# Second attention of a vision tower: one stream set ahead of the other, with the norm, router and expert choice of stream 0 placed among the last units of stream 1

**Profile.** How to read it: one execution, slowest core, us unless ns; L and a number is a source line. 1 busy time by engine, 2 the same in 40 slices (tenths; PEclk the granted TensorE clock), 3 DMA queues, 4 the chain that set the end, 5 groups by cost and what they waited for, 6 DMA issues and landing times.

```text
span 982.5 us, 16189 instructions
## 1 busy us (share of the span) xinstructions
PE 882.8 (90%) x5438; PEld 624.7 (64%) x5438; DVE 770.2 (78%) x1728; ACT 519.8 (53%) x1630; POOL 221.6 (23%) x257
## 2 busy tenths in 40 slices
PE   3988898999998899799989889889998988988998
PEld 2666456777666545687766555477875654557786
DVE  7778776999668777699956887679996688758986
ACT  5724775544472477544447157654446435764444
POOL 8045001222105400122200630022220143011222
PEclk9999997999989999899989999979999899998999
DMA  5000000000100000000010000000000000000000
GB/s 185 2 1 0 1 1 1 1 2 13 37 1 1 0 2 0 1 2 1 13 37 2 1 1 1 1 0 2 6 8 13 2 0 1 1 1 1 1 14 13
DMA packets 11602, 9.11 MB, mean 9 GB/s; under 512 B 9856, under 2 KB 10112, under 8 KB 11520
## 3 DMA queue, kind: packets, MB, share of 16 engines
q1 hardware_dynamic: 11520, 8.08, 3.0%
HBM read 5.72 MB, written 2.36 MB: 8 GB/s over the span
## 4 chain that ended last, share of the span: by engine, by line
PE 66%; DVE 25%; ACT 5%; issue 3%; POOL 1%; DMA 0%; DVEq 0%
PE PS L1453 10%; PE PS L1440 5%; PE PS L1444 5%; PE PS L1445 4%; PE PS L1316 4%; PE PS L1441 4%; DVE km L933 3%; PE PS L1348 3%; PE PS L1331 2%; PE PS L1182 2%; PE PS L1206 2%; PE PS L1151 2%; PE PS L1193 2%; DVE t L871 2%; DVE t L885 2%
## 5 line engine op out<-in xcount | busy, mean ns | idle before, releaser
L724 ACT ACTIVATE sg<-PS 128x384 f32<-128x384 f32 x264 | 129.2, 491 | 166.0 <-PE PS L1441 160.9
L1090 DVE TENSOR_TENSOR tg<-sg,PS 128x384 f32<-128x384 f32 x264 | 143.3, 548 | 14.1 <-ACT sg L724 10.5
L507 POOL TENSOR_TENSOR km<-tg,km 128x384 f32<-128x384 f32 x88 | 89.0, 1011 | 286.6 <-DVE tg L1090 232.7
L1099 DVE TENSOR_TENSOR km<-tg,km 128x384 f32<-128x384 f32 x176 | 124.5, 707 | 9.8 <-ACT km L718 3.9
L1453 PE MATMUL PS<-km,w2t 128*64 128x192 f32 x1056 | 105.3, 335 | 2.5 <-DVE km L1099 2.5
L666 ACT ACTIVATE t<-PS,ex 128x128 f32<-128x128 f32 x256 | 90.3, 372 | 30.8 <-DVE ex L944 30.8
L1440 PE MATMUL PS<-xs,w1h 128*128 128x384 f32 x264 | 102.0, 386 | 0.0
L1444 PE MATMUL PS<-xs,w3h 128*128 128x384 f32 x264 | 95.2, 361 | 2.3 <-DVE tg L1090 2.3
L1441 PE MATMUL PS<-xs,w1l 128*128 128x384 f32 x264 | 90.9, 344 | 0.0
L1445 PE MATMUL PS<-xs,w3l 128*128 128x384 f32 x264 | 90.8, 344 | 0.0
L1453 PEld LDWEIGHTS PS<-km,w2t 128*64 128x64 f32 x1056 | 68.0, 136 | 31.5 <-issue 21.0
(11 more groups left out here) (202 smaller groups left out, 1912.4 us busy)
## 6 DMA issues: line engine op xcount, KB each, us to landing
img<-in_x_dram SPq DMA_DIRECT2D x8, 288.0 KB, 3.9
out_dram<-ot SPq DMA_DIRECT2D x16, 144.0 KB, 2.4
km<-in_up_dram SPq DMA_DIRECT2D x2, 704.0 KB, 7.9
wt<-in_small_dram SPq DMA_DIRECT2D x1, 704.0 KB, 6.3
cst<-in_consts_dram SPq DMA_DIRECT2D x1, 544.0 KB, 4.7
w2t<-in_down_dram SPq DMA_DIRECT2D x1, 352.0 KB, 8.9
km<-in_small_dram SPq DMA_DIRECT2D x1, 192.0 KB, 5.0
km<-in_experts_dram SPq DMA_DIRECT2D x1, 64.0 KB, 6.0
```

The source lines that it names most:

```text
L507: nc.gpsimd.tensor_tensor(hh[:, n % HH], tg[:, n % 3], wbs[:, c % 2], ALU.mult).then_inc(s_hp.sem, 1)
L724: A(sg[:, n % 2], PS[:, n % 2, 0:CW], ACT.Silu).then_inc(s_sg.sem, 1)
L1090: V.tensor_tensor(tg[:, n % 3], sg[:, n % 2], PS[:, 2 + n % 2, 0:CW], ALU.mult).then_inc(s_tg.sem, 1)
L1099: V.tensor_tensor(hh[:, n % HH], tg[:, n % 3], wbs[:, c % 2], ALU.mult).then_inc(s_hd.sem, 1)
```

**Timings so far.**

| what | before |
|---|---|
| time, median of 3 (lowest to highest) | 981.71 us (977.43 to 982.12) |
| the profiled execution: time / span | 984.26 us / 982.5 us |
| TensorE busy | 882.8 us (90%) |
| VectorE busy | 770.2 us (78%) |
| ScalarE busy | 519.8 us (53%) |
| GpSimd busy | 221.6 us (23%) |
| mean granted TensorE clock | 0.961 |
| chain that ended last: TensorE / VectorE / ScalarE | 66% / 25% / 5% |

**Task.**

```python
h = tok(x)                                        # 2x2 convolution, one-head attention
h = h + lru(_layernorm(h))                        # complex linear recurrence over the tokens
x = _layernorm(h)                                 # the second half, h = h + ffn(x)
hn = _rmsnorm(x, ln1_w)
q, k, v = hn @ wq.T, hn @ wk.T, hn @ wv.T         # 4 query heads, 2 key/value heads of 16
q, k = rope(q), rope(k)
att = softmax(where(causal, q @ k.T / 4, -1e30))
x = x + (att @ v) @ wo.T
flat = _rmsnorm(x, ln2_w)
probs = softmax(flat @ router_w.T)                # 8 experts
tp, ti = top_k(probs, 2); tp = tp / (sum(tp) + 1e-9)
for e in range(8):                                # computed for all experts, weighted by 0 if not chosen
    out = out + weights[:, e:e+1] * ((silu(flat @ w1[e].T) * (flat @ w3[e].T)) @ w2[e].T)
return h + x + out
```

**Patch.** Most semaphores of the second attention are now one for each stream (`Lane`), and the unit functions take stream and unit. The loops are replaced by one written-out order for each engine. Stream 0 runs its first units while stream 1's rotations, masks and values are still being made; after that the two streams alternate with stream 0 ahead. The norm, router and copies of stream 0 stand among the last units of stream 1, in other PSUM banks (`dup_bank`), the first two steps of the expert products stand before stream 1's last projection, and stream 1's norm and router follow them. Of the 20 idle products that the tensor engine issued before the second attention, 14 stay. The space of `on` moves inside its tile. The amount of other work is the same. The diff, cut (the middle of each written-out list is left out):

```diff
+        class Lane:
+
+
+            def __init__(self, name, per):
+                self.sem, self.per = ctx.enter_context(nc.semaphore(name)), per
+
+            def at(self, r, n):
+
+                return r * self.per + n
+
+        def lanes(name, per):
+            return [Lane(f"{name}_{st}", per) for st in range(2)]
...
-        on = [t[:, 2, 0:2 * S].rearrange("q (r s) -> q r s", r=2) for t in t4]
+        on = [t[:, 2, HW:HW + 2 * S].rearrange("q (r s) -> q r s", r=2) for t in t4]
...
+        def dup_bank(st, q):
+
+            return 5 if st else (2, 1, 3)[q]
...
                 rotated(0, 0)
+                rotated(0, 1)
+                tail_queries(0)
                 rotated(1, 0)
-                rotated(0, 1)
                 rotated(1, 1)
                 rotated(0, 2)
+                rotated(0, 3)
+                tail_queries(1)
                 rotated(1, 2)
-                rotated(0, 3)
                 rotated(1, 3)
-
-                hm = cst[:, C_HM:C_HM + 8].unsqueeze(1).unsqueeze(3).broadcast_to([128, PAIRS, 8, QB])
-                for st in range(2):
-                    pool.wait_ge(s_rq[0].sem, s_rq[0].at(r, 2, st))
-                    q = q2[st][:, :].rearrange("q (i s) -> q i s", s=S)[:, :, QA:].unsqueeze(2).broadcast_to([128, PAIRS, 8, QB])
-                    nc.gpsimd.tensor_tensor(qt[st].rearrange("q (i h s) -> q i h s", i=PAIRS, h=8), q, hm, ALU.mult).then_inc(s_qt.sem, 1)
-
-                for st in range(2):
-                    pool.wait_ge(s_h3.sem, s_h3.at(r, 2 * PAIRS))
-                    nc.gpsimd.tensor_tensor(h2[st][:, :], h2[st][:, :], h3[st][:, :], ALU.add).then_inc(s_h23.sem, 1)
+                stream_sum(0)
+                stream_sum(1)
...
+                        act.wait_ge(s_h3[h // 2].sem, s_h3[h // 2].at(r, 2 * (h % 2) + 2))
+                        if h % 2 == 0:
+                            act.wait_ge(s_t2[h // 2].sem, s_t2[h // 2].at(r, U2 - 1))
...
-                for w in range(2 * U2):
-                    attn2_exp(w)
-                    if w >= 2:
-                        attn2_out(w - 2)
-                attn2_out(2 * U2 - 2)
-                attn2_out(2 * U2 - 1)
-                norm(3, 1)
...
+                square(1, 3)
+                statistics(3)
+                values_out(0)
+                mask_k(0, 0)
+                mask_k(1, 0)
+                attn2_exp(0, 0)
+                attn2_exp(0, 1)
+                values_out(1)
+                mask_k(0, 1)
+                mask_k(1, 1)
+                attn2_out(0, 0)
+                attn2_exp(0, 2)
+                attn2_exp(0, 3)
+                attn2_out(0, 1)
+                attn2_exp(1, 0)
+                attn2_exp(0, 4)
+                attn2_out(0, 2)
+                attn2_exp(1, 1)
+                attn2_exp(0, 5)
+                attn2_out(0, 3)
+                attn2_out(1, 0)
+                attn2_exp(1, 2)
...
+                attn2_exp(0, 11)
+                attn2_out(0, 9)
+                attn2_out(1, 5)
+                attn2_exp(1, 7)
+                attn2_exp(1, 8)
+                attn2_out(1, 6)
+                attn2_out(0, 10)
+                square(3, 0)
+                attn2_out(0, 11)
+                attn2_exp(1, 9)
+                attn2_out(1, 7)
+                square(3, 1)
+                log(3, 3, 0, rstd, 1, 1.0)
+                attn2_exp(1, 10)
+                attn2_out(1, 8)
+                root(3, 0, rstd)
+                log(3, 3, 1, rstd, 1, 1.0)
+                attn2_exp(1, 11)
+                attn2_out(1, 9)
+                root(3, 1, rstd)
+                square(3, 2)
+                attn2_out(1, 10)
+                router_exp(0)
+                inputs_high(0, 0)
+                inputs_high(0, 1)
+                attn2_out(1, 11)
+                inputs_high(0, 2)
+                log(3, 3, 2, rstd, 1, 1.0)
+                root(3, 2, rstd)
+                square(3, 3)
+                log(3, 3, 3, rstd, 1, 1.0)
+                root(3, 3, rstd)
+                weights_high(0, 0)
+                weights_out(0)
+                router_exp(1)
...
-                for hf in range(2):
-                    for st in range(2):
-                        dve.wait_ge(s_rq[1].sem, s_rq[1].at(r, 2, st))
-                        for h in range(NH * hf + 1, NH * hf + NH):
-                            V.tensor_scalar(first(km[st][:, h]), first(k2[st][:, :]), cst[:, C_HM + h:C_HM + h + 1], None,
-                                            ALU.mult).then_inc(s_kd.sem, 1)
...
-                attn2_max(0)
-                attn2_max(1)
-                for w in range(2 * U2 + 3):
-                    if w < 2 * U2:
-                        attn2_weights(w)
-                    if w + 2 < 2 * U2:
-                        attn2_max(w + 2)
-                    if last_kind(w - 3):
-                        residual(w - 3)
-                    if last_kind(w - 2):
-                        attn2_values(w - 2)
-                scale(3, flat)
...
+                normed(3)
+                masked(0, 0)
+                rotate(0, 2)
+                masked(1, 0)
+                rotate(0, 3)
+                attn2_max(0, 0)
+                rotate(1, 2)
+                attn2_max(0, 1)
+                rotate(1, 3)
+                attn2_weights(0, 0)
+                attn2_weights(0, 1)
+                masked(0, 1)
+                masked(1, 1)
+                attn2_max(0, 2)
+                attn2_max(0, 3)
+                attn2_weights(0, 2)
+                attn2_max(1, 0)
+                attn2_weights(0, 3)
+                attn2_max(0, 4)
+                attn2_max(1, 1)
+                attn2_weights(1, 0)
+                attn2_max(0, 5)
+                attn2_weights(0, 4)
+                attn2_max(1, 2)
+                attn2_max(0, 6)
...
+                attn2_max(1, 9)
+                residual(1, 1)
+                attn2_values(0, 3)
+                attn2_weights(1, 9)
+                attn2_max(1, 10)
+                residual(0, 3)
+                attn2_max(1, 11)
+                attn2_weights(1, 10)
+                scale(3, flat, 0)
+                attn2_values(1, 2)
+                scale(3, flat, 1)
+                attn2_weights(1, 11)
+                residual(1, 2)
+                route(0, 0)
+                route(0, 1)
+                route(0, 2)
+                route(0, 3)
+                route(0, 4)
+                route(0, 5)
+                route(0, 6)
+                inputs_low(0, 0)
+                route(0, 7)
+                route(0, 8)
+                inputs_low(0, 1)
+                route(0, 9)
+                route(0, 10)
+                route(0, 11)
+                attn2_values(1, 3)
+                inputs_low(0, 2)
+                route(0, 12)
+                residual(1, 3)
+                route(0, 13)
+                route(0, 14)
+                route(0, 15)
+                route(0, 16)
+                scale(3, flat, 2)
+                route(0, 17)
+                scale(3, flat, 3)
+                weights_low(0, 0)
+                route(1, 0)
+                route(1, 1)
...
+                    if n == 3 and h % 2 == 0:
+                        pe.wait_ge(s_e2[h // 2].sem, s_e2[h // 2].at(r, U2))
...
-                idle_products(0, 14)
-                states_out(0)
-                idle_products(3, 2)
-                centred(1, h2, 0)
-                idle_products(3, 2)
-                states_out(1)
-                var(1, 0)
-                idle_products(3, 2)
-                centred(1, h2, 1)
-                queries(0)
-                states_out(2)
...
-                for w in range(4):
-                    score2(w)
-                for w in range(2 * U2 + 2):
-                    if w < 2 * U2:
-                        turn2(w)
-                    if w + 4 < 2 * U2:
-                        score2(w + 4)
-                    if 1 <= w <= 2 * U2:
-                        value2(w - 1)
-                    if last_kind(w - 2):
-                        project2(w - 2)
-                for h in range(4):
-                    var(3, h)
-                for st in range(2):
...
+                    if n == 0:
+                        pe.wait_ge(s_tk[0].sem, s_tk[0].at(r, 2))
+                    if n == 1:
+                        pe.wait_ge(s_xl.sem, s_xl.at(r, CHUNKS))
...
-                for q in range(CHUNKS):
-                    doubled(0, q)
-                pe.wait_ge(s_tk.sem, r * 2 * TOPK + 4)
...
+                idle_products(0, 14)
+                states_out(0)
+                states_out(1)
+                centred(1, h2, 0)
+                centred(1, h2, 1)
+                var(1, 0)
+                states_out(2)
+                var(1, 1)
+                queries(0)
+                states_out(3)
+                centred(1, h2, 2)
+                queries(1)
+                var(1, 2)
+                centred(1, h2, 3)
```

(242 more changed lines are left out.)

168 lines of the change are left out of this document (60 added, 108 removed).

**Forecast.** The prediction took TensorE to bound the middle of the second attention, with some 15 us a round within reach around it. Counting a little under half, 6.5 us a round, 26 us in all, gave 956 us, range 937 to 979 us.

**Effect.** The edit saved 3.9% of the run time.

| | before | after |
|---|---|---|
| time, median (lowest to highest) | 981.91 us (977.43 to 982.92), 4 runs | 942.25 us (941.61 to 943.35), 4 runs |
| the profiled execution: time / span | 984.26 us / 982.5 us | 943.35 us / 941.6 us |
| ratio after to before | | 0.9606, 95% interval 0.9575 to 0.9637 |

The kernel became 3.9% faster, 39.7 us by the medians, which is 9.9 us for each of the four rounds.

The account below looks back on a forecast made before the run.

Parts of the forecast that it names:

- The middle is bound by TensorE, nothing is gained there.: Second attention, 350 to 390 us of round two: TensorE busy 37.67 of 40.00 us, so a new unit order gains nothing.
- The gain comes from the stretches around, where TensorE is idle: 13.6 us a round and 1.6 us of clock.: Before and after the middle, 307.5 to 416 us: TensorE idle 13.6 us a round, about 1.6 us lost to half clock.
- Stream 0's start runs under VectorE at full load, and gives a little under half of its 7.6 us a round like the rest.: Ahead of the second attention: stream 0 starts under stream 1's rotations and masks, where VectorE is busy 8.30 of 8.30 us.
- Router and choice of stream 0 take TensorE's slots and hold up the units.: Under stream 1's units: stream 0's router, norm and copies take TensorE slots; small route steps delay maxima and weights on VectorE.
- The way to the other side: one stream nearly alone at each end, about 3 us a round.: Both ends of the attention: about 3 us lost a round; without tail gain 993 us; chance of slower 0.11.
- The sum, 6.5 us a round, 956 us.: Whole kernel: about 6.5 us gained a round, 26 us in four rounds, giving 956 us.
- A little under half of the 15 us: Stretches around the middle: some 15 us a round within reach, of which about 6.5 us was counted on.

**Why the prediction was right in direction, and too small.**

The main cause of the 39.7 us: one stream (stream 0) is set ahead, and the two ends that this leaves are filled with other work. Its first units run while the other stream is still being prepared; with that overlap alone undone the kernel took 966.77 us, 24.5 us more. Its norm, router and copies run among the other stream's last units; with these alone put back behind the last unit it took 964.92 us, 22.7 us more. (942.25 us was run apart from these; by the ratios to the kernel before the two are 21.9 and 20.0 us.)

The lead without this work costs time. With start and tail both put back as before, and only the lead kept, the kernel took 1000.68 us, 17.0 us more than the kernel before beside it (983.65 us). Giving that kernel the new start brought 35.8 us (964.92 us), giving it the new tail 19.1 us (981.55 us), giving it both 58.4 us (942.25 us; 56.4 us by the ratios 1.0180 and 0.9606). So the two add up within 4 us. The start alone leaves a gain of 18.7 us over the kernel before, the tail alone 2.1 us, and both together 39.7 us; the run with the tail alone is the least certain, as the median of ten times from 976.75 to 986.92 us. The two runs with the old start also had the old order of the masks, which does not suit a lead, so part of the 17.0 us, and of what the new start brought, goes with that order.

Point by point:

- **The middle is bound by TensorE, nothing is gained there.** Held. It is 93 to 97% busy in every order tried; in the run with start and tail as before the new order of the units alone won nothing.
- **The gain comes from the stretches around, where TensorE is idle: 13.6 us a round and 1.6 us of clock.** The place was right. Within it the count was short. Between the first idle product and the first product of the down projection the second round shrank from 117.7 to 109.3 us, 8.4 us. Idle time gave 3.7 us of that (16.3 to 12.6 us) and busy time 4.7 us (101.4 to 96.7 us). Much of that busy time never mattered: the six idle products removed took 1.13 us for each two in the trace of before, 3.4 us, and with them put back into the new order the kernel still took 943.08 us. They were filler in a wait, and the busy column counted them as work; with them the start had 7.6 + 3.4 = 11.0 us a round within reach, not 7.6.
- **Stream 0's start runs under VectorE at full load, and gives a little under half of its 7.6 us a round like the rest.** This is the step that failed. The 7.6 us are what TensorE was idle ahead of 350 us in the second round. The start gave 8.9 us a round: 35.8 us beside the old tail, 39.3 us beside the new one. The 39.3 us part into two. With the new order kept but no unit allowed before the preparation's end the kernel took 966.77 us, so 24.5 us are the overlap; with the old order it took 981.55 us, so 14.8 us, uncertain by some 5 us, are the order of the preparation. Those 14.8 us do not come from a shorter preparation, which took 36.20 us a round in the old order and 36.24 us in the new, but from the units behind it, 67.99 against 63.83 us. Two things are seen there. The first maximum comes 1.65 us a round earlier after the first score, as the masks end earlier; VectorE's load was not a fixed sum, for the 48 masks took 30.9 us before (715 ns each) and 22.1 us after (521 ns each), with 30.8 us in the changed kernel where its old start was put back, and 22.1 or 22.2 us in all runs that kept the new order. And the old order of the masks made TensorE wait 8.7 us in four rounds for masks of the stream that is ahead, the new one 1.0 us or nothing. The two overlap in time, and no run parts them.
- **Router and choice of stream 0 take TensorE's slots and hold up the units.** Held, and it was cheap. The units grew from 60.65 to 64.30 us a round, the tail shrank from 20.90 to 13.09 us. With the tail alone put back the kernel took 964.92 us, so the move was worth 22.7 us, 5.7 us a round, of the 7.6 us (idle 6.0, clock 1.6) counted there. The traces show 4.2 us of it between the first score and the first product of the down projection; most of the rest stands in stretches with the same instructions in both kernels, at another clock.
- **The way to the other side: one stream nearly alone at each end, about 3 us a round.** The loss is real: with the lead alone the kernel lost 17.0 us in four rounds, 4.3 us a round, and TensorE was busy 8.82 of 12.48 us and 7.11 of 12.06 us at the ends of the second round. How much of it is the lone stream stays open. About half, 2.2 us a round, stands ahead of the first value product, where TensorE also waited 2.17 us for masks made in an order that suits strict alternation. The loss did not decide the time because the change fills those very ends with other work: 9.85 of 10.10 us and 8.73 of 9.45 us.
- **The sum, 6.5 us a round, 956 us.** Measured were 9.9 us a round and 942.25 us. "A little under half of the 15 us" should have been two thirds, and most of the difference is the start. The direction was right for the reason given, TensorE's slack in the stretches around the middle. The share of a little under half had no row behind it; the measured time stood near the lower end of the wide range of 937 to 979 us.

The Trainium skill says in "Perfetto Trace Analysis", section "Optimization Strategies", that the aim is to keep the matmul engine at as high a utilization as possible. This case agrees only with a caution: the run with six idle products more had TensorE busier in the stretch (27.34 against 26.07 of 30.48 us) and was no faster.

**What to carry to other kernels.**

A lead of one stream over its twin leaves each end with one chain, where every hand-over between engines shows. It has to be paid for by other work placed into the ends: here the work at the start alone more than paid for it (18.7 us under the kernel before), the work at the tail alone about did (2.1 us under it). So such a change is to be judged as a whole, and undone in parts to be understood. When the order of the units changes, the order in which their inputs are made has to change with it, or the stream that is ahead waits for the inputs of the other. When the reachable gain is counted from an engine's idle time, first take out what the engine does only to pass the time, and look whether an instruction of the busiest engine is slow because of when it runs.

**What the runs showed of the hardware.**

**The same VectorE instruction took from 473 to 1,275 ns, and it was slow only beside GpSimd.** The line of the masks in the groups by line, first of the kernel before, then of the kernel after (busy us, mean ns):

```profile
L933 DVE TENSOR_SCALAR km<-k,cst 128x512 f32<-128x512 f32 x48 | 30.9, 715 | 0.0
```

```profile
L984 DVE TENSOR_SCALAR km<-k,cst 128x512 f32<-128x512 f32 x48 | 22.1, 521 | 0.0
```

GpSimd's timeline beside the block of masks at 334.12 to 341.84 us of the kernel before:

```profile
334.47 0.98 POOL L475 TENSOR_TENSOR q<-t 128x288 f32<-128x288 f32 x1
335.41 0.98 POOL L475 TENSOR_TENSOR k<-t 128x288 f32<-128x288 f32 x1
336.35 2.43 POOL L495 TENSOR_TENSOR t<-q,cst 128x512 f32<-128x512 f32 x2
```

GpSimd is slowed too: L475 takes 0.79 to 0.80 us ahead of the block and 0.98 us in it. VectorE's and GpSimd's timelines of the kernel after, where the masks stand in three groups:

```profile
317.79 1.27 DVE L984 TENSOR_SCALAR km<-k,cst 128x512 f32<-128x512 f32 x3
...
319.64 1.81 DVE L984 TENSOR_SCALAR km<-k,cst 128x512 f32<-128x512 f32 x3
...
322.04 0.68 DVE L994 TENSOR_REDUCE ex<-PS 128x4 f32<-128x512 f32 x1
...
326.61 2.45 DVE L984 TENSOR_SCALAR km<-k,cst 128x512 f32<-128x512 f32 x6
```

```profile
319.80 0.97 POOL L491 TENSOR_TENSOR q<-t 128x288 f32<-128x288 f32 x1 [2.43 <-DVE t L978]
...
324.09 2.05 POOL L491 TENSOR_TENSOR k<-t 128x288 f32<-128x288 f32 x2
```

Three masks took 1.27 us with GpSimd idle and 1.81 us beside one of its products, and the last six 2.45 us, after its work had ended at 326.14 us. The line at 322.04 us is stream 0's first maximum, ahead of stream 1's last masks. The eight traces of this case hold 384 masks; the 272 that overlap no GpSimd instruction took at most 487 ns, and every longer one overlaps one. That the two engines hinder each other is read from this coincidence; no run here measured it by itself. The Trainium skill, "SBUF — State Buffer", section "Who interferes with whom", states that a VectorE instruction in a two-port mode, which `tensor_scalar` can enter, and GpSimd take turns on a shared port pair, each blocking the other for a whole instruction. The longer times on both sides agree with that.

**The same instructions took 39.8 to 44.5 us, depending on the clock granted.** From the second round on, the stretch from a round's first transposes to the first idle product has the same instructions in both kernels. In the kernel after it took 39.80 us at a granted clock of 1.00 in the second round and 44.54 us at 0.89 in the third; before it took 42.8 us at 0.92 in rounds 2 to 4. The phases at the lower clock fall elsewhere from round to round and from kernel to kernel. Differences of 2 to 3 us in one round therefore say little, and the times of stretches above are means of four. The Trainium skill, "TensorE: Matmul & The Clock Gate", section "What's actually happening", gives two states, 1.2 and 2.4 GHz. The trace agrees: in the kernel before the granted clock is 0.50 from 398.0 to 401.0 us and 1.00 from 401.3 to 404.5 us. The variance after the attention starts in the first of these: its eight products took 3.63 us, and eight products of the same shape took 2.10 us in the second round of the kernel after at a granted clock of 1.00.
